# Anchor attention with each head padded to 64 rows, in a fused video adapter kernel

## The chip, the cores and the metric

The kernel runs on one core of one Trainium2 chip. The metric is device time of one execution in microseconds (us), as the median of several runs. TensorE (PE in the profile) multiplies matrices, VectorE (DVE), ScalarE (ACT) and GpSimd (POOL) do the elementwise work, SyncE (SP) issues the transfers. Each engine runs its own program, and they meet at semaphores alone. All data is fp32.

## The reference, cut to what matters

The input is 16 clips of 16 frames of 196 patches (14 x 14) with 768 channels, and one class token a frame. It is projected to 192 channels (`ph`), and three branches are made of that: a 3 x 3 depthwise convolution per frame (`local`), a convolution over time of the frame differences `delta` with a small MLP (`transition`), and attention over "anchors". The three are normalized, weighted by a gate for each clip, added, projected back to 768 channels and added to the input. The anchor branch is what changes:

```
sal = abs(delta).mean(-1)
_, idx = top_k(sal, 8)                        # 8 patches a frame
anchor = (ph + delta)[bi, ti, idx]            # 16 clips x 16 frames x 8 x 192
tok = anchor.transpose(0, 2, 1, 3).reshape(b * 8, t, 192)
q, k_, v = split(tok @ attn_in_w.T + attn_in_b, 3)   # 4 heads of 48
att = softmax(einsum('bhqd,bhkd->bhqk', q, k_) / sqrt(48))
out = einsum('bhqk,bhkd->bhqd', att, v)       # heads joined to 192
out = (out @ attn_out_w.T + attn_out_b) @ aproj_w.T + aproj_b
anchor_map = zeros_like(ph).at[bi, ti, idx].add(out); anchor_map = layernorm(anchor_map)
```

The gate of a clip needs the mean of the anchors' output, so that a clip's fused output can only be made once its 16 frames are through the first half.

## The kernel before, in words

A clip has eight pairs of frames, and the unit of work is a pair: 2 x 196 = 392 columns. For pair `s` TensorE runs `down` (six blocks of 128 input channels, two matmuls each, line 363), and for pair `s - 1` `local` (line 378), `hidden` (three blocks, line 398) and `transition` (three blocks, line 409). `stats` (line 421) sums squares for the layer norms, `salience` (line 386) sums the absolute deltas over channels, and `up_block` (line 428) projects a pair of the clip before back to 768 channels. An fp32 matmul shows in the trace as two passes, each with its weight load.

The attention of a clip is one chain for all 16 x 8 = 128 tokens, with a mask that lets a token see only tokens of its own anchor rank. It is spread over the first pair of the next clip (`first_pair` on every engine); the loop `other_pairs` runs pairs 1 to 7. For the last clip there is no next one, and its chain runs at the end with what is left. Each engine's order of work is written out by hand, and `CHAIN` lists the steps of the chain per engine: a step's place in the list is the count that others wait for. `link` makes VectorE wait for each of its own steps of the chain.

TensorE's steps are `heads` (q and k of each head: 2 x 4 x 2 matmuls of 48 weight columns on 128 tokens, line 455, banks 4 and 5), `values` (line 462, into bank 4 once q is taken from it), `scores` (line 468, contraction over 48 rows), `turn` (transposes the probabilities, line 475), `mix` (line 481, 48 weight columns), `attn_out` (two halves x four heads, contraction over 48, line 489), then `anchors`, `mean_gate1`, `gate2` and `anchor_var`. In `first_pair`:

```
down_blocks(s, (0, 1, 2, 3)); stats(s - 2); heads(c); down_blocks(s, (4, 5))
values(c); scores(c); local(s - 1); hidden(s - 1, (0, 1)); salience(s); hidden(s - 1, (2,))
turn(c); transition(s - 1, (0,)); mix(c); transition(s - 1, (1,)); attn_out(c)
transition(s - 1, (2,)); chain_end(c, with_up)
```

VectorE runs taps of the convolution (line 1003) and of the convolution in time (`tconv`, lines 981 and 985), then `take_heads` (q and k with their bias, line 1072), `newton_start` (line 1046), `delta` (line 955), the last taps, `softmax_top` (line 1078 on), `anchor_source` (line 964), `softmax_end`, `take_turned` (ST, line 1095), `newton_end` (lines 1051 to 1056), `take_mixed` (OH, line 1100), `topk` (line 1024), and then `chain_end` with `take_projected` (line 1105).

ScalarE runs `take_ph` (PH, line 654, once `down` is done), `conv_gelus` (line 702, `local` needs it), `take_values` (VV, line 728), `tconv_gelu_of` (line 678, `hidden` needs it), `take_abs`, `attn_exp` (line 732), `take_local` (line 669), and `hidden_gelus` (line 685, `transition` needs them). A change between functions loads a table. GpSimd adds the halves of absolute deltas and squares, gathers the tokens (line 857) and adds the anchors' result to the fused output (line 867).

At the start SyncE issues nine loads of weights. TensorE and VectorE wait for all of them (`wts_loaded`, lines 335 and 933) before they fold weights together; only after that do the first pairs begin, since TensorE lets the loads of `XA` go when it has issued the setup.

## Time and profile before

| | |
|---|---|
| median of 3 runs | 4304.74 us (4292.5 to 4306.11) |
| profiled execution | span 4295.7 us; the page gives no other time of it |
| TensorE's mean granted clock | 0.963 |
| VectorE, ScalarE, GpSimd | busy 81%, 50%, 49% |
| DMA | 109 GB/s over the span, 33.2% of 16 engines |

The span runs from the first to the last instruction on the core. "Busy" is the share of it in which the engine ran at least one instruction; matmuls are pipelined, so that one pass begins before the one ahead has ended, and the distance of two starts tells more than the duration of one. The granted clock is a share of TensorE's full 2.4 GHz. In a timeline a line merges several instructions of a kind; the number in brackets is the engine's idle time ahead of it, with what it waited for.

### The profile page before, as it was taken

How to read it: one execution, taken by the hardware profiler on the slowest of the kernel's cores; microseconds unless marked ns; L12 is line 12 of the kernel's file. 1: busy time of each engine (PE TensorE's matmuls, PEld its weight loads, DVE VectorE, ACT ScalarE, POOL GpSimd, SP SyncE). 2: the span in 40 equal slices, each digit the busy share in tenths (PEclk: the TensorE clock that was granted, in tenths of full speed). 3: DMA queues.
4: the chain of work that ended last, by engine and by line, in shares of the span. 5: the costliest groups of instructions: out<-in, count | busy, mean ns of one | idle time of the engine just before them, and what ended most of it. 6: DMA issues, size and time to landing. Idle time of an engine off the chain costs nothing. (4 is left out here: it accounts for less than half of the span.)

```text
span 4295.7 us, 80750 instructions
## 1 busy us (share of the span) xinstructions
PE 4080.5 (95%) x13092; PEld 2164.3 (50%) x13092; DVE 3479.3 (81%) x6739; ACT 2128.7 (50%) x3353; POOL 2099.2 (49%) x4616
## 2 busy tenths in 40 slices
PE   6889999999999999999999999999999999999988
PEld 3345555555455555555555555554555555555554
DVE  5768878787887878888788888878888788887865
ACT  2445545454554545555455454545545455454541
POOL 3325446364553536546354454645545354553532
PEclk8889999999999999999999999999999999999989
DMA  3114333242332323324232332324333233332415
GB/s 92 44 30 133 107 107 123 96 132 81 130 129 96 113 100 129 112 97 132 98 117 96 124 121 96 125 88 132 118 102 129 91 117 107 124 123 85 129 68 200
DMA packets 112190, 469.69 MB, mean 109 GB/s; under 512 B 12752, under 2 KB 12880, under 8 KB 111936
## 3 DMA queue, kind: packets, MB, share of 16 engines
q1 hardware_dynamic: 112032, 468.33, 33.2%
q14 instruction: 150, 1.23, 0.1%
q8 instruction: 8, 0.13, 0.0%
HBM read 313.36 MB, written 154.93 MB: 109 GB/s over the span
## 5 line engine op out<-in xcount | busy, mean ns | idle before, releaser
L428 PE MATMUL PS<-FU,W 96*128 (+1 forms) x3072 | 1138.9, 509 | 57.0 <-POOL FU L867 40.5
L1003 DVE SCALAR_TENSOR_TENSOR CV<-PH,VA,CV 96x406 f32<-96x406 f32 x2048 | 1151.3, 632 | 5.1 <-issue 3.1
L363 PE MATMUL PS<-XA,WD 128*96 128x392 f32 x3072 | 1097.9, 496 | 0.6 <-ACT W1P L646 0.6
L857 POOL COPY G<-PD (+1 forms) x2048 | 753.8, 415 | 496.1 <-issue 483.8
L867 POOL TENSOR_TENSOR FU<-FU,Z (+1 forms) x2048 | 568.1, 304 | 814.2 <-issue 465.8
L428 PEld LDWEIGHTS PS<-FU,W 96*128 96x128 f32 x3072 | 594.7, 196 | 524.5 <-issue 134.7
L363 PEld LDWEIGHTS PS<-XA,WD 128*96 128x96 f32 x3072 | 503.2, 164 | 510.1 <-issue 478.6
L1017 DVE SCALAR_TENSOR_TENSOR XC<-PS,VP,XC 128x392 f32<-128x392 f32 x744 | 454.1, 622 | 286.6 <-PE PS L428 283.8
L398 PE MATMUL PS<-TV,W1P 96*128 96x392 f32 x1536 | 583.3, 517 | 18.0 <-ACT TV L678 18.0
L409 PE MATMUL PS<-H,W 128*96 128x392 f32 x1536 | 543.8, 501 | 0.0
L714 ACT ACT_TABLE_LOAD x128 | 164.2, 1283 | 645.3 <-PE PS L421 645.1
L398 PEld LDWEIGHTS PS<-TV,W1P 96*128 96x128 f32 x1536 | 288.5, 195 | 302.0 <-issue 158.3
L839 POOL TENSOR_TENSOR ADS<-AD 96x392 f32<-96x392 f32 x128 | 133.4, 1042 | 621.9 <-ACT AD L662 588.9
L844 POOL TENSOR_TENSOR SQS<-SQ 96x392 f32<-96x392 f32 x256 | 326.2, 1274 | 224.8 <-ACT SQ L674 158.1
L691 ACT ACTIVATE NRM<-PS,VA 96x392 f32 (+1 forms) x256 | 135.5, 578 | 519.3 <-PE PS L409 519.3
L409 PEld LDWEIGHTS PS<-H,W 128*96 128x96 f32 x1536 | 250.3, 165 | 247.6 <-issue 212.2
L378 PE MATMUL PS<-GL,W 96*96 96x392 f32 x1024 | 363.2, 498 | 10.0 <-ACT GL L702 10.0
L685 ACT ACTIVATE H<-PS,VP 128x392 f32<-128x392 f32 x384 | 219.8, 581 | 255.2 <-PE PS L398 255.0
L873 POOL TENSOR_TENSOR NRM<-NRM,RY 96x784 f32 (+1 forms) x128 | 323.2, 2525 | 15.2 <-DVE RY L1053 15.2
L985 DVE SCALAR_TENSOR_TENSOR TV<-DL,VA,TV 96x392 f32<-96x392 f32 x512 | 297.8, 621 | 0.0
L678 ACT ACTIVATE TV<-TV 96x784 f32<-96x784 f32 x128 | 109.8, 858 | 309.5 <-DVE TV L985 309.5
L378 PEld LDWEIGHTS PS<-GL,W 96*96 96x96 f32 x1024 | 167.0, 164 | 177.1 <-issue 157.8
(129 smaller groups left out, 4289.9 us busy)
## 6 DMA issues: line engine op xcount, KB each, us to landing
XA<-xp SPq DMA_DIRECT2D x264, 588.0 KB, 3.7
XC<-xp SPq DMA_DIRECT2D x248, 588.0 KB, 4.2
out<-XC SPq DMA_DIRECT2D x248, 588.0 KB, 3.1
out<-XA SPq DMA_DIRECT2D x8, 588.0 KB, 3.0
W<-w SPq DMA_DIRECT2D x1, 2016.0 KB, 13.2
XA<-xcls SPq DMA_DIRECT2D x1, 768.0 KB, 4.4
outcls<-XA SPq DMA_DIRECT2D x1, 768.0 KB, 3.3
WD<-wdown SPq DMA_DIRECT2D x1, 576.0 KB, 4.3
```

The lines of the kernel that those rows point to most:

```text
L363: mm = nc.tensor.matmul(PS[0:HA, m, 0:PT], WD[:, k, HA * m:HA * m + HA], XA[:, k, :], start=(k == 0), stop=(k == KC - 1))
L378: mm = nc.tensor.matmul(PS[0:HA, 2 + m, 0:PT], LPW[:, h, HA * m:HA * m + HA], GL[:, h, :], start=(h == 0), stop=(h == 1))
L398: mm = nc.tensor.matmul(PS[:, (0, 1, 6)[m], 0:PT], W1P[:, h, 128 * m:128 * m + 128], TV[:, h, :], start=(h == 0), stop=(h == 1))
L409: mm = nc.tensor.matmul(PS[0:HA, 2 + m, 0:PT], W2[:, k, HA * m:HA * m + HA], H1[:, k, :], start=(k == 0), stop=(k == KH - 1))
L428: mm = nc.tensor.matmul(PS[:, bank + m % 2, 0:PT], UP[:, h, 128 * m:128 * m + 128], FU[:, k & 1, h, :], start=(h == 0), stop=(h == 1))
L844: nc.gpsimd.tensor_tensor(SQS[:, n, :], SQ[:, 0, :], SQ[:, 1, :], ALU.add).then_inc(sq_summed, 1)
L857: last = nc.gpsimd.tensor_copy(G[:, b & 1, :, ds((2 * j + f) * TOPK + r, 1)], PD[:, s & 1, :, ds(token + f * HW, 1)])
L867: last = nc.gpsimd.tensor_tensor(at, at, Z[:, :, ds((2 * j + f) * TOPK + r, 1)], ALU.add)
L873: nc.gpsimd.tensor_tensor(at, at, RY[:, 1:2, :].to_broadcast([HA, 2, PT]), ALU.mult).then_inc(normed_trans, 1)
L985: tap = v.scalar_tensor_tensor(out=TV[:, h, :], in0=src, scalar=TDW[:, h, k:k + 1], in1=TV[:, h, :], op0=ALU.mult, op1=ALU.add)
L1003: tap = v.scalar_tensor_tensor(out=dst, in0=src, scalar=LDW[:, h, k:k + 1], in1=dst, op0=ALU.mult, op1=ALU.add)
L1017: v.scalar_tensor_tensor(out=place[:, m, :], in0=PS[:, bank + m % 2, 0:PT], scalar=VP[:, KH + m:KH + m + 1], in1=place[:, m, :], op0=ALU.a ...
```

## The change

A head's 48 rows are padded to 64, so that two heads fill 128 rows: heads 0 and 2 lie in rows 0 to 47 of the two "slots", heads 1 and 3 in rows 64 to 111 (`side` 0 and 1). The weights of q, k and v move from `W` into a tile `AIN` with zeros in the padding; `AOUT` and `VH` (the heads' biases) take the same layout. The zeros are set by GpSimd, and SyncE waits for that before it issues the five loads into these tiles, after the seven others.

- `heads` has a matmul for two heads: 8 in place of 16, with 128 weight columns.
- `take_heads` and `take_mixed` take 128 x 256 elements in place of 48 x 512.
- `scores` contracts over 64 rows, the two sides in the upper and lower half of the array and in banks 4 and 5; the mask step is split by bank into `masked0` and `masked1`.
- `values` writes 256 columns instead of 192. Bank 4 now holds scores, so it runs after `masked0`, behind `hidden(s - 1, (0, 1))`; on ScalarE `take_values` moves from ahead of `tconv_gelu_of` to behind `attn_exp`.
- `mix` writes the two sides to the two halves of the partitions of bank 5.
- `attn_out` contracts over both heads of a slot: 4 matmuls in place of 8.

```diff
--- before.py
+++ after.py
@@ -31,6 +31,8 @@
...
+HW64 = 64
+HPAD = HEADS * HW64
 V96 = {}
@@ -41,19 +43,20 @@
...
 _at = 0
-for _name, _n in (("lpw", 2 * A), ("up", 2 * C), ("attn_in", 2 * 3 * A), ("aproj", 2 * A),
-                  ("gate1", 4 * A), ("gate2", 2 * 3 * A)):
+for _name, _n in (("lpw", 2 * A), ("up", 2 * C), ("aproj", 2 * A),
+                  ("gate1", 4 * A), ("gate2", 2 * 3 * A), ("attn_in", 2 * 3 * A)):
     W96[_name] = (_at, _n)
...
 NW96 = _at
+NW = NW96 - 2 * 3 * A
 NSETUP = 2 * A + 2 * HID
...
 CHAIN = {
-    "pe": ["qk", "v", "scores", "turned", "mixed", "out", "anchor", "mean_gate1", "gate2", "var"],
-    "act": ["v", "exp", "square", "gelu", "gate_exp", "rsqrt", "rsqrt_sq"],
-    "dve": ["dp", "dp_scaled", "tok", "q", "k", "masked", "max", "shifted", "sum", "recip", "prob",
+    "pe": ["qk", "scores", "v", "turned", "mixed", "out", "anchor", "mean_gate1", "gate2", "var"],
+    "act": ["exp", "v", "square", "gelu", "gate_exp", "rsqrt", "rsqrt_sq"],
+    "dve": ["dp", "dp_scaled", "tok", "q", "k", "masked0", "masked1", "max", "shifted", "sum", "recip", "prob",
             "turned", "mixed", "out", "anchor", "ap", "ap_scaled", "centred", "gate1", "gate2",
@@ -77,12 +80,13 @@
...
         WD = sb("WD", [128, KC, A])
-        W = sb("W", [HA, NW96])
+        W = sb("W", [HA, NW])
+        AIN = sb("AIN", [HA, 2, 3 * HPAD])
         W1P = sb("W1P", [HA, 2, HID])
         W2 = sb("W2", [128, KH, A])
-        AOUT = sb("AOUT", [DH, HEADS, A])
+        AOUT = sb("AOUT", [128, 2, A])
         VA = sb("VA", [HA, NV96])
-        VH = sb("VH", [DH, 3, HEADS])
+        VH = sb("VH", [128, 3, 2])
         VP = sb("VP", [128, KH + 2 * KC])
@@ -98,7 +102,7 @@
...
-        LPW, UP, AIN = wt("lpw", A), wt("up", C), wt("attn_in", 3 * A)
+        LPW, UP = wt("lpw", A), wt("up", C)
         APR, GW1, GW2 = wt("aproj", A), wt("gate1", A), wt("gate2", 3 * A)
@@ -131,13 +135,13 @@
...
         TOK = sb("TOK", [HA, 2, NANC])
-        QH = sb("QH", [DH, HEADS, NANC])
-        KHD = sb("KHD", [DH, HEADS, NANC])
-        VV = sb("VV", [NANC, A])
+        QH = sb("QH", [128, 2, NANC])
+        KHD = sb("KHD", [128, 2, NANC])
+        VV = sb("VV", [NANC, HPAD])
         S = sb("S", [NANC, HEADS, NANC])
...
         SM = sb("SM", [NANC, 3, HEADS])
-        OH = sb("OH", [DH, HEADS, NANC])
+        OH = sb("OH", [128, 2, NANC])
         A1 = sb("A1", [HA, 2, NANC])
@@ -160,6 +164,7 @@
...
         holds = sem("holds")
+        padding_zero = sem("padding_zero")
         setup_pe = sem("setup_pe")
@@ -213,7 +218,7 @@
...
-        WEIGHT_LOADS = 10
+        WEIGHT_LOADS = 13
@@ -251,10 +256,21 @@
...
                 sp.sem_inc(stored_xa[h], 16)
-            for dst, src in ((WD[:], wdown), (W[:], w96), (XC[0:HA].rearrange("p k n -> p (k n)")[:, 0:NSETUP], wsetup),
-                             (W2[:], w2), (AOUT[:], aout), (VA[:], v96), (VH[:], v48), (VP[:], v128),
+            for dst, src in ((WD[:], wdown), (W[:], w96[:, 0:NW]), (XC[0:HA].rearrange("p k n -> p (k n)")[:, 0:NSETUP], wsetup),
+                             (W2[:], w2), (VA[:], v96), (VP[:], v128),
                              (CST[:], consts)):
                 sp.dma_start(dst, src).then_inc(wts_loaded, 16)
+
+            sp.wait_ge(padding_zero, 3)
+            sp.dma_start(AIN[:].rearrange("p h (q d) -> p (h q) d", d=HW64)[:, :, 0:DH],
+                         w96[:, NW:NW96].rearrange("p (q d) -> p q d", d=DH)).then_inc(wts_loaded, 16)
+            for side in range(2):
+                at = slice(HW64 * side, HW64 * side + DH)
+                heads_here = aout.rearrange("p (slot side) n -> p slot side n", side=2)[:, :, side, :]
+                sp.dma_start(AOUT[at], heads_here).then_inc(wts_loaded, 16)
+                bias_here = v48.rearrange("p part (slot side) -> p part slot side", side=2)[:, :, :, side]
+                with nc.allow_non_contiguous_dma(reason="192 bytes of bias"):
+                    sp.dma_start(VH[at], bias_here).then_inc(wts_loaded, 16)
@@ -449,23 +465,28 @@
...
                 for part in range(2):
-                    for hd in range(HEADS):
-                        col = part * A + hd * DH
+                    for slot in range(2):
+                        col = part * HPAD + slot * 128
                         for h in range(2):
-                            mm = nc.tensor.matmul(PS[0:DH, 4 + part, hd * NANC:(hd + 1) * NANC], AIN[:, h, col:col + DH],
+                            mm = nc.tensor.matmul(PS[:, 4 + part, slot * NANC:(slot + 1) * NANC], AIN[:, h, col:col + 128],
                                                   TOK[:, h, :], start=(h == 0), stop=(h == 1))
...
-            def values(c):
-                pe.wait_ge(chain_dve, after("dve", c, "q"))
-                for h in range(2):
-                    mm = nc.tensor.matmul(PS[:, 4, 0:A], TOK[:, h, :], AIN[:, h, 2 * A:3 * A], start=(h == 0), stop=(h == 1))
-                mm.then_inc(chain_pe, 1)
-
             def scores(c):
                 pe.wait_ge(chain_dve, after("dve", c, "k"))
-                for hd in range(HEADS):
-                    mm = nc.tensor.matmul(PS[:, 5, hd * NANC:(hd + 1) * NANC], QH[:, hd, :], KHD[:, hd, :], start=True, stop=True)
+                for slot in range(2):
+                    for side in range(2):
+                        at = slice(HW64 * side, HW64 * side + HW64)
+                        mm = nc.tensor.matmul(PS[:, 4 + side, slot * NANC:(slot + 1) * NANC], QH[at, slot, :],
+                                              KHD[at, slot, :], start=True, stop=True)
+                mm.then_inc(chain_pe, 1)
+
+            def values(c):
+
+                pe.wait_ge(chain_dve, after("dve", c, "masked0"))
+                for h in range(2):
+                    mm = nc.tensor.matmul(PS[:, 4, 0:HPAD], TOK[:, h, :], AIN[:, h, 2 * HPAD:3 * HPAD],
+                                          start=(h == 0), stop=(h == 1))
                 mm.then_inc(chain_pe, 1)
@@ -477,17 +498,21 @@
...
                 pe.wait_ge(chain_dve, after("dve", c, "turned"))
-                for hd in range(HEADS):
-                    mm = nc.tensor.matmul(PS[0:DH, 5, hd * NANC:(hd + 1) * NANC], VV[:, hd * DH:(hd + 1) * DH], ST[:, hd, :],
-                                          start=True, stop=True)
+                pe.wait_ge(chain_dve, after("dve", c, "masked1"))
+                for slot in range(2):
+                    for side in range(2):
+                        at = slice(HW64 * side, HW64 * side + HW64)
+                        col = (2 * slot + side) * HW64
+                        mm = nc.tensor.matmul(PS[at, 5, slot * NANC:(slot + 1) * NANC], VV[:, col:col + HW64],
+                                              ST[:, 2 * side + slot, :], start=True, stop=True)
                 mm.then_inc(chain_pe, 1)
...
                 for m in range(2):
-                    for hd in range(HEADS):
-                        mm = nc.tensor.matmul(PS[0:HA, 4, m * NANC:(m + 1) * NANC], AOUT[:, hd, HA * m:HA * m + HA],
-                                              OH[:, hd, :], start=(hd == 0), stop=(hd == HEADS - 1))
+                    for slot in range(2):
+                        mm = nc.tensor.matmul(PS[0:HA, 4, m * NANC:(m + 1) * NANC], AOUT[:, slot, HA * m:HA * m + HA],
+                                              OH[:, slot, :], start=(slot == 0), stop=(slot == 1))
                 mm.then_inc(chain_pe, 1)
@@ -551,10 +576,10 @@
...
                 down_blocks(s, (4, 5))
-                values(c)
                 scores(c)
...
                 hidden(s - 1, (0, 1))
+                values(c)
                 salience(s)
@@ -600,9 +625,9 @@
...
             heads(c)
-            values(c)
             scores(c)
             stats(s - 2, False)
+            values(c)
             turn(c)
@@ -725,7 +750,7 @@
...
                 act.wait_ge(chain_pe, after("pe", c, "v"))
-                nc.scalar.activation(VV[:], PS[:, 4, 0:A], ACT.Identity).then_inc(chain_act, 1)
+                nc.scalar.activation(VV[:], PS[:, 4, 0:HPAD], ACT.Identity).then_inc(chain_act, 1)
@@ -755,10 +780,10 @@
...
                 conv_gelus(s - 1)
-                take_values(c)
                 tconv_gelu_of(s - 1)
...
                 attn_exp(c)
+                take_values(c)
                 take_local(s - 1, PAIRS - 1)
@@ -803,8 +828,8 @@
...
             s, c = NPAIR, B - 1
+            attn_exp(c)
             take_values(c)
-            attn_exp(c)
             rsqrts(s - 2)
@@ -829,6 +854,8 @@
...
             pool.memset(DL[:, :, T + 1, :], 0.0).then_inc(consts_set, 1)
+            for pad in (AIN, AOUT, VH):
+                pool.memset(pad[:], 0.0).then_inc(padding_zero, 1)
             for done in (gathered, sq_summed, scattered, normed_trans):
@@ -1069,16 +1096,18 @@
...
                 for part, dst, step in ((0, QH, "q"), (1, KHD, "k")):
-                    link(v.tensor_tensor(dst[:], PS[0:DH, 4 + part, 0:HEADS * NANC].rearrange("p (h n) -> p h n", h=HEADS),
-                                         VH[:, part, :].unsqueeze(2).to_broadcast([DH, HEADS, NANC]), ALU.add), c, step)
+                    link(v.tensor_tensor(dst[:], PS[:, 4 + part, 0:2 * NANC].rearrange("p (h n) -> p h n", h=2),
+                                         VH[:, part, :].unsqueeze(2).to_broadcast([128, 2, NANC]), ALU.add), c, step)
...
                 dve.wait_ge(chain_pe, after("pe", c, "scores"))
-                link(v.scalar_tensor_tensor(out=S[:], in0=PS[:, 5, 0:HEADS * NANC].rearrange("p (h n) -> p h n", h=HEADS),
-                                            scalar=float(DH) ** -0.5,
-                                            in1=MASK.unsqueeze(1).to_broadcast([NANC, HEADS, NANC]),
-                                            op0=ALU.mult, op1=ALU.add), c, "masked")
+                for side in range(2):
+                    link(v.scalar_tensor_tensor(out=S[:, 2 * side:2 * side + 2, :],
+                                                in0=PS[:, 4 + side, 0:2 * NANC].rearrange("p (h n) -> p h n", h=2),
+                                                scalar=float(DH) ** -0.5,
+                                                in1=MASK.unsqueeze(1).to_broadcast([NANC, 2, NANC]),
+                                                op0=ALU.mult, op1=ALU.add), c, f"masked{side}")
                 link(v.tensor_reduce(SM[:, 0, :], S[:], AX.X, ALU.max), c, "max")
@@ -1097,8 +1126,8 @@
...
                 dve.wait_ge(chain_pe, after("pe", c, "mixed"))
-                link(v.tensor_tensor(OH[:], PS[0:DH, 5, 0:HEADS * NANC].rearrange("p (h n) -> p h n", h=HEADS),
-                                     VH[:, 2, :].unsqueeze(2).to_broadcast([DH, HEADS, NANC]), ALU.add), c, "mixed")
+                link(v.tensor_tensor(OH[:], PS[:, 5, 0:2 * NANC].rearrange("p (h n) -> p h n", h=2),
+                                     VH[:, 2, :].unsqueeze(2).to_broadcast([128, 2, NANC]), ALU.add), c, "mixed")
```

## Rows read from the trace of the kernel before

**Rows 1.** Busy time of each engine, of the page.

```profile
PE 4080.5 (95%) x13092; PEld 2164.3 (50%) x13092; DVE 3479.3 (81%) x6739; ACT 2128.7 (50%) x3353; POOL 2099.2 (49%) x4616
```

**Rows 2.** Stretches: us, busy us (instructions) of each engine, clock, DMA share, GB/s.

```profile
2556.13:2585.06 28.93, 28.68 (x87) 14.63 (x86) 25.82 (x51) 15.94 (x25) 16.98 (x36) 1.00 0.39 125
2585.06:2634.74 49.68, 45.79 (x216) 28.24 (x215) 35.49 (x78) 23.93 (x39) 14.25 (x38) 0.97 0.11 37
```

**Rows 3.** Timeline of TensorE, one first pair: start, us, what, count, idle before.

```profile
2592.89 0.89 PE L421 MATMUL PS<-SQS,ONES 96*96 96x392 f32 x2 [1.72 <-POOL SQS L844]
2593.71 3.69 PE L455 MATMUL PS<-TOK,W 96*48 96x128 f32 x32
2597.33 2.87 PE L363 MATMUL PS<-XA,WD 128*96 128x392 f32 x8
2600.04 0.81 PE L462 MATMUL PS<-W,TOK 96*128 96x192 f32 x4
2600.79 1.16 PE L468 MATMUL PS<-KHD,QH 48*128 48x128 f32 x8
2602.38 2.87 PE L378 MATMUL PS<-GL,W 96*96 96x392 f32 x8 [0.44 <-ACT GL L702]
2605.09 2.80 PE L398 MATMUL PS<-TV,W1P 96*128 96x392 f32 x8
...
2609.98 0.60 PE L475 MATMUL PS<-CST,S 128*128 128x128 f32 x4
2610.42 1.48 PE L409 MATMUL PS<-H,W 128*96 128x392 f32 x4
2611.83 1.07 PE L481 MATMUL PS<-ST,VV 128*48 128x128 f32 x8
...
2615.29 1.98 PE L489 MATMUL PS<-OH,AOUT 48*96 48x128 f32 x16 [0.90 <-DVE OH L1100]
```

**Rows 4.** Stretches of 6.4 us from the heads' start, first low one.

```profile
257.81:264.21 6.40, 6.40 (x35) 5.68 (x36) 6.37 (x13) 0.00 (x0) 0.00 (x0) 0.70 0.01 3
```

**Rows 5.** Timeline of ScalarE, the first pair of rows 3.

```profile
2600.35 1.06 ACT L654 ACTIVATE PH<-PS,VA 96x392 f32<-96x392 f32 x2 [1.80 <-PE PS L363]
...
2603.59 0.86 ACT L678 ACTIVATE TV<-TV 96x784 f32<-96x784 f32 x1 [1.12 <-DVE TV L985]
...
2607.32 0.80 ACT L669 ACTIVATE NRM<-PS 96x784 f32<-96x784 f32 x1
...
2609.43 1.54 ACT L685 ACTIVATE H<-PS,VP 128x392 f32<-128x392 f32 x3
```

**Rows 6.** Timeline of VectorE, the first pair of rows 3.

```profile
2598.64 0.68 DVE L1072 TENSOR_TENSOR QH<-PS,VH 48x512 f32<-48x512 f32 x1
...
2600.07 1.03 DVE L1046 SCALAR_TENSOR_TENSOR RT<-PS,EPSC,RT 96x784 f32<-96x784 f32 x1
2601.45 1.04 DVE L955 TENSOR_TENSOR DL<-PH 96x392 f32<-96x392 f32 x2 [0.35 <-ACT PH L654]
...
2611.95 1.69 DVE L1053 TENSOR_TENSOR RY<-RY,RT 96x784 f32<-96x784 f32 x1
```

**Rows 7.** Timeline of TensorE and VectorE, the last clip's attention.

```profile
4141.41 5.91 PE L455 MATMUL PS<-TOK,W 96*48 96x128 f32 x32 [7.65 <-DVE TOK L1067]
...
4164.35 0.42 DVE L1105 TENSOR_TENSOR A<-PS,VA 96x256 f32<-96x256 f32 x1 [0.38 <-PE PS L489]
```

**Rows 8.** Timeline of TensorE, a first pair with a low clock.

```profile
2332.47 5.36 PE L455 MATMUL PS<-TOK,W 96*48 96x128 f32 x32
...
2355.72 2.12 PE L489 MATMUL PS<-OH,AOUT 48*96 48x128 f32 x16 [0.90 <-DVE OH L1100]
```

**Rows 9.** Timeline of TensorE, the start of the kernel.

```profile
18.74 4.77 PE L340 MATMUL PS<-XC 96*96 96x384 f32 x8 [18.74 <-DMA CST<-consts]
```

**Rows 10.** DMA queue, 16:17 and 17:18 us: packets, MB, engines' share.

```profile
q1 hardware_dynamic: 404, 0.26, 117.5%
...
q1 hardware_dynamic: 152, 0.08, 64.7%
```

## The prediction

> **What bounds the kernel now.** The first view is the page's list of busy shares: TensorE is busy 95% of the span, VectorE 81%, nothing else over half [rows 1]. So I look for what TensorE streams and where it stands still. The stretches view splits a clip: a pair in the middle of a clip takes 28.93 us, of which TensorE is busy 28.68, and no attention work lies in it; the first pair of a clip, which carries the attention of the clip before, takes 49.68 us with 45.79 busy [rows 2]. The change can pay in this first pair alone: 15 such stages (clips 0 to 14), plus the attention of clip 15 at the end, where no next clip covers it.
>
> The timelines of one stage at full clock (heads at 2593.71 us; below, t is counted from there) show the order. TensorE waits 1.72 us for GpSimd's sum of squares, streams the q and k matmuls (t 0 to 3.62), two blocks of the down projection (to 6.33), values (to 7.08) and scores, waits 0.44 for ScalarE's gelu, runs local (t 8.67) and hidden (11.38), turns the probabilities (16.27), and starts transition at 16.71; before attn_out (21.58) it waits 0.90 for VectorE's copy of the mix [rows 3]. From attn_out on, each step waits for the one before on another engine, so what attn_out gains reaches the end of the stage.
>
> The clock is the second thing. In the first 6.4 us after the heads start, the granted clock was 1.00 in six of the 15 stages and 0.50 to 0.73 in nine, [rows 4] showing the first of the nine. These lie right behind the 1.72 us wait, which the change leaves. 1.00 is 2.4 GHz, 0.50 is 1.2 GHz.
>
> **The change part by part.** An fp32 matmul shows as two passes. In the heads 32 passes of 128 columns take 3.62 us, 0.113 each [rows 3].
>
> *Heads, 16 matmuls to 8.* 16 passes go: 16 x 0.113 = 1.81 us, whether 48 or 128 weight columns are loaded, since turn's loads are 128 wide and its passes run at 0.44 / 4 = 0.11 [rows 3]. Heads end at t 1.81, the down blocks (2.71) at 4.52, and ScalarE can take PH at about 4.85 instead of 6.64 [rows 3, 5].
>
> *q and k on VectorE.* 256 elements on 128 partitions instead of 512 on 48: 0.68 to 0.42 us each, the last taken from a copy of 256 with a broadcast bias [rows 6, 7]. But QH stands behind the temporal taps and starts at t 4.93 either way [rows 6], so k is ready at 5.8, not 6.3, and scores can't start at 4.52.
>
> *Scores and values change places.* Scores: 8 passes at t 5.86, 0.86 us one behind another, 0.43 if the two row tiles run side by side. Either way local waits for the gelu, which follows PH: 8.67 - 1.79 = 6.88. The difference of 0.43 is hidden there. A new standstill of 1.2 us ahead of scores and 0.1 to 0.6 behind takes the place of 0.44: this is what is late next. Delta on VectorE comes behind newton's first step, at t 6.87 instead of 7.74, so the temporal gelu ends at 9.87 instead of 10.74 [rows 5, 6] and hidden starts at 10.0 (before 11.38), 0.4 behind the end of local (9.59).
>
> *Values behind hidden.* 4 passes of 256 columns instead of 192: 4 x 0.213 = 0.85 us instead of 0.75. They end at t 13.6; turn then starts at 15.8 (before 16.27). ScalarE's copy of v now stands behind exp, with take_local, a table load and the three hidden gelus queued behind it. Before, local was copied at 13.61 and the first gelu came at 15.72, 2.11 later [rows 5]; now v is copied at 13.85 to 14.25 (256 columns, about 0.40), so the first gelu comes at about 16.3 and transition starts at 16.95, 0.24 later than before. Most of the gain so far ends here.
>
> *Masking in two halves.* Two operations of about 0.45 replace one of 0.68: +0.2 us, spent while TensorE runs local and hidden. Cost nothing there; if that cover went, 0.2.
>
> *Mix and attn_out.* ST follows turn, so VectorE begins newton's end 0.5 earlier; OH costs 0.42 instead of 0.68. Newton's multiplication took 1.69 us here beside GpSimd's sum [rows 6]; I count nothing for that. So OH is ready 0.5 + 0.26 = 0.76 earlier, and attn_out moves from 21.58 to about 20.7: 0.85, if transition's first block and mix (0.43 to 0.86 by tiles) end by then, which they do at 20.1 to 20.5. Then attn_out has 8 passes instead of 16: 8 x 0.12 = 0.95 us, from 16 in 1.98 [rows 3]. One stage at full clock: 0.85 + 0.95 = 1.8 us.
>
> In the stages with a low clock the heads took 5.36 us and attn_out began at t 23.25 [rows 8]. There the removed passes are worth up to twice as much; PH and everything through hidden comes 1.9 earlier, without the 0.4 wait for the temporal gelu. Transition comes 0.35 earlier, turn 1.05; attn_out by 1.05 + 0.26 and the uncontended multiplication, about 1.6, at the end of transition's second block. With its own 0.95: 2.55 us.
>
> Array modes are the place for a rule that speaks against this change. The trace has small-tile groups already: mix, 48 columns wide, starts 1.41 us behind the start of a 4-pass transition block whose passes need 1.31 [rows 3], so a change costs 0.1 us. The Trainium skill, "TensorEngine Tiling (Array Packing)", "Key Properties", says that a change of tiling mode drains the engine. By the rule alone four changes cost extra in each stage; by the row 4 x 0.1 x 15 = 6 us, and the kernel before pays most of that too. I count 2 us in all.
>
> *The load of the weights.* The padded attention weights come last in 2304 pieces of 192 bytes, behind a wait for three more memsets on GpSimd, with AOUT and the biases in some 670 pieces. SP stands in that wait until about 5.2 us; the loads of XA behind it wait for TensorE's setup anyway. The whole kernel starts when the last weight has landed, 18.74 us [rows 9]. Lower bound 0: the bytes are the same. For small pieces: in one of the last stretches 404 packets moved in 1 us, in the next 152 [rows 10]. At 404, 2304 pieces take 5.7 us against 2.0 for the same 432 KB at the start's mean rate (3.6 MB in some 17 us), and the rest 1.5 more: +5. At 152 it would be +17. The engines were full in the first of the two (share 117.5%) and running out in the second (64.7%), so I take the first, and +4 as setup overlaps a little.
>
> *The last clip.* Nothing covers it: heads ran 5.91 us, and afterwards VectorE waits for TensorE at each step [rows 7]. Heads -2.3, q and k -0.5, values out of the way of scores -0.85 + the second mask 0.2, mix and OH -0.5. At attn_out the filler taps on VectorE run on, and VectorE waited only 0.38 more [rows 7], so 16 passes less 8 bring just that. About -4 us.
>
> **Sum.** Six stages x 1.8 + nine x 2.55 = 10.8 + 23.0 = 33.8; less 2 for modes; the last clip 4; the load of weights -4. Net 32 us. The page gives the profiled execution's span alone, 4295.7 us; the median of the runs is 4304.74, 9.0 above it, and the runs lie 13.6 apart. I put the net on the median: 4304.7 - 32 = 4273 us.
>
> **Rivals.**
> 1. *The clock comes back around attn_out.* Stage 8, low at the heads, also waits 0.90 ahead of attn_out, and its 16 passes there took 2.12 us against 1.98 [rows 3, 8]: the clock fell again in them, and near that place in seven stages. With a wait of 0 to 0.25 and half the passes it may stay up: at most 7 x 1.7 (the price of a low stretch, rival 3) = 12 us more, 4261; if more heads too run at full clock, 4250. Against: two new standstills, below.
> 2. *ScalarE keeps the gain.* The copy of v waits behind hidden, and attn_out starts no earlier than now. Then only its own passes are saved: 15 x 0.95 = 14 us, 4 from the end, less up to 17 for the load: 4290 to 4304. For it: transition comes 0.24 late in my own schedule at full clock. Against: OH follows turn on VectorE, and turn does not wait for the gelus.
> 3. *The new standstills drop the clock: slower.* The 1.3 to 1.8 us ahead of local and the 0.7 between turn and transition are of the size of the 1.72 behind which nine stages ran low. A low stretch cost 1.7 us (heads 5.36 against 3.69). One more of them per stage leaves a gain of about 0.3 to 0.6; from two in each stage it decides: 3.4 - 2.25 = 1.15 x 15 = 17 us, plus 4 for the load, minus 4: about 4322. Against: scores now lie in the middle of the first of the two, and the second is short.
> 4. *The tiles don't run side by side.* Then scores and mix take 0.86 each. Both are covered, so the time is that of the forecast, 4273 to 4278.
>
> **How the numbers follow.** Three tenths of a per cent (13 us) is about what the measurement can tell from none. The forecast, rival 4 with it: 0.50 (4256 to 4291). Rival 1: 0.15. Rival 2: 0.22, most of it within 13 us of now. Rival 3: 0.13, of which 0.02 stays within. Faster 0.66, same 0.22, slower 0.12. Range 4246 to 4304, which leaves out rival 3 and a small part of 1 and 2 (about 2 in 10); it takes in the bounds of the mode changes and the load of weights but for the +17 together with rival 2.
>
> **What would show it.** Right: heads in about 1.8 us at full clock, q and k 0.42 each, scores waiting for k at t 5.9, local at 6.9, the first hidden gelu at 16.3, attn_out in under 1 us at about 20.7, and stages shorter by 1.8 to 2.6; first setup matmul at 22 to 24 us. Wrong: attn_out at 21.5 or later, more stretches at 1.2 GHz between scores and transition, or a setup that starts past 30 us.

## The result and the profile after

The changed kernel took 4262.5 us (median of four runs, 4256.05 to 4270.94), the kernel before on the same chip 4301.07 (4292.5 to 4306.11): a ratio of 0.9908, with a 95% interval of 0.989 to 0.9927. The predicted time was 4273, 10.5 us above. The profiled execution took 4261.68 us; its span is 36.0 shorter than that of before.

Below, t is again the time from a stage's heads. The busy shares of the page, answering [rows 1], and the view of clocks (span, mean granted clock):

```profile
PE 4021.7 (94%) x12708; PEld 2106.4 (49%) x12708; DVE 3467.9 (81%) x6755; ACT 2131.6 (50%) x3353; POOL 2091.7 (49%) x4619
...
core 0: 4259.7 us, clock 0.965
```

TensorE does 384 instructions less: 24 in each of 16 stages. The clock hardly moved. There are two levels only, so the time at 1.2 GHz is the span x 2 x (1 - clock), some 300 us; the clock's records add up to 300.2 (before 315.9). This is called the low time below. A stage ran low at the heads when its granted clock was under 1.00 in the first 6.4 us from them; a full-clock stage had 1.00 up to its anchors. Stretches of the stage of clip 5, with the pair ahead of it, as in [rows 2] (us, busy us of each engine, clock, DMA share, GB/s):

```profile
1509.26:1538.16 28.90, 28.65 (x87) 14.60 (x86) 25.79 (x51) 15.94 (x25) 16.95 (x36) 1.00 0.39 125
1538.16:1585.97 47.81, 42.87 (x191) 24.78 (x190) 34.76 (x79) 24.04 (x39) 14.46 (x38) 0.96 0.12 38
```

The ordinary pair is what it was, the first pair of a clip 1.87 us shorter. The timeline of TensorE in a full-clock stage after (clip 10; start, us, what, count, idle before), answering [rows 3]:

```profile
2825.15 0.89 PE L437 MATMUL PS<-SQS,ONES 96*96 96x392 f32 x2 [1.75 <-POOL SQS L871]
2825.88 1.95 PE L471 MATMUL PS<-TOK,AIN 96*128 96x128 f32 x16
...
2831.83 0.72 PE L480 MATMUL PS<-KHD,QH 64*128 64x128 f32 x8 [1.37 <-DVE KHD L1099]
2832.73 2.87 PE L394 MATMUL PS<-GL,W 96*96 96x392 f32 x8 [0.18 <-ACT GL L727]
2835.99 2.87 PE L414 MATMUL PS<-TV,W1P 96*128 96x392 f32 x8 [0.40 <-ACT TV L703]
...
2841.83 0.60 PE L496 MATMUL PS<-CST,S 128*128 128x128 f32 x4
2842.81 1.56 PE L425 MATMUL PS<-H,W 128*96 128x392 f32 x4 [0.38 <-ACT H L710]
2844.30 0.66 PE L506 MATMUL PS<-ST,VV 128*64 128x128 f32 x8
...
2846.86 1.11 PE L514 MATMUL PS<-OH,AOUT 128*96 128x128 f32 x8 [0.41 <-DVE OH L1129]
2847.81 1.48 PE L425 MATMUL PS<-H,W 128*96 128x392 f32 x4
2849.38 1.11 PE L522 MATMUL PS<-A,W 96*96 96x128 f32 x8
```

Every wait of the forecast's schedule stands here: scores wait for k (1.37), local for the gelu (0.18), hidden for the temporal gelu (0.40), transition for the hidden gelu (0.38). Scores run in 0.72 us and mix in 0.66, where before they took 1.16 and 1.07 for as many passes: the tiles run side by side.

VectorE in the same stage, answering [rows 6]:

```profile
2844.80 1.67 DVE L1083 TENSOR_TENSOR NRM<-NRM,RY 96x784 f32<-96x784 f32 x1
2846.39 0.41 DVE L1129 TENSOR_TENSOR OH<-PS,VH 128x256 f32<-128x256 f32 x1
...
2848.80 0.16 DVE L1057 COPY IDX<-IDN 1x16 uint32 x1 [0.23 <-DVE IDN L1055]
2848.91 0.42 DVE L1134 TENSOR_TENSOR A<-PS,VA 96x256 f32<-96x256 f32 x1
```

A, which takes attn_out's result, stands behind the top-k search that ends with IDX. And the timeline of TensorE of a stage with a low clock (clip 9), with the stretch of its local and hidden, answering [rows 8] and [rows 4]:

```profile
2569.31 3.51 PE L471 MATMUL PS<-TOK,AIN 96*128 96x128 f32 x16
...
2577.63 3.82 PE L394 MATMUL PS<-GL,W 96*96 96x392 f32 x8 [1.52 <-ACT GL L727]
2581.24 3.58 PE L414 MATMUL PS<-TV,W1P 96*128 96x392 f32 x8
...
2592.82 1.11 PE L514 MATMUL PS<-OH,AOUT 128*96 128x128 f32 x8 [0.41 <-DVE OH L1129]
```

```profile
2579.00:2583.00 4.00, 4.00 (x8) 2.01 (x7) 3.77 (x7) 3.64 (x7) 1.14 (x1) 0.57 0.00 0
```

The clock was low at the heads (16 passes in 3.51 us), back in scores, and low again in local and hidden, behind the new 1.52 us wait. Twelve of 15 stages ran low at the heads (nine before), four a second time here. But the low heads cost less: on average a stage with low heads reached anchors 1.40 us behind a full-clock one (24.90 against 23.50), before 3.54 (28.43 against 24.89).

The start, answering [rows 9] and [rows 10]: TensorE's first matmul, and the loads' queue from 15 to 16 us.

```profile
19.56 5.43 PE L356 MATMUL PS<-XC 96*96 96x384 f32 x8 [19.56 <-DMA VH<-v]
...
q1 hardware_dynamic: 830, 0.16, 149.4%
```

The small pieces moved at 830 a microsecond, twice the 404 that I had assumed: the load cost 0.8 us. The last clip, answering [rows 7]:

```profile
4110.80 3.75 PE L471 MATMUL PS<-TOK,AIN 96*128 96x128 f32 x16 [7.64 <-DVE TOK L1094]
...
4129.68 0.41 DVE L1134 TENSOR_TENSOR A<-PS,VA 96x256 f32<-96x256 f32 x1
```

A starts 18.88 us behind the heads; before it was 22.94 [rows 7]. So where did 36.0 us go? The heads of clip 0 start 3.2 later (261.05 against 257.81). Of this 0.8 is the load; the rest is not shown to come of the change, since in the six runs below that run the same program up to there (the first four, fill_scores and early_out) these heads start anywhere from 258.14 to 260.51. From heads to heads a clip takes 256.65 us instead of 258.91: 15 x 2.26 = 33.9 saved. And 5.4 are saved from the last heads to the end.

### The profile page after: what moved, and what is told of

The parts are those of the page before. It is cut to its first block and busy times, and to the rows that moved or that the text cites. A ratio compares the mean times of both kernels' runs of the same rounds, so it can differ in the third digit from the quotient of the medians.

```text
span 4259.7 us, 80034 instructions
## 1 busy us (share of the span) xinstructions
PE 4021.7 (94%) x12708; PEld 2106.4 (49%) x12708; DVE 3467.9 (81%) x6755; ACT 2131.6 (50%) x3353; POOL 2091.7 (49%) x4619
## 3 DMA queue, kind: packets, MB, share of 16 engines
q1 hardware_dynamic: 115056, 468.33, 33.9%
## 5 line engine op out<-in xcount | busy, mean ns | idle before, releaser
L894 POOL TENSOR_TENSOR FU<-FU,Z (+1 forms) x2048 | 559.3, 300 | 792.5 <-issue 470.9
```

The source lines that it names most:

```text
L894: last = nc.gpsimd.tensor_tensor(at, at, Z[:, :, ds((2 * j + f) * TOPK + r, 1)], ALU.add)
```

## The experiments

The theory: the gain is fewer passes and shorter waits on the chain to anchors. The rival: it is mostly the clock, which stays low for a shorter time. Each edit is against the changed kernel unless said. Ratios are to the kernel before; the changed kernel's own interval is 0.989 to 0.9927. Those of heads_twice, out_twice, tiles_twice, values_early, fill_scores, fill_stats and early_out overlap it: there the difference of the medians is not clear of noise, and the reading rests on the stages of one profiled execution each.

**Heads twice** (heads_twice).

```diff
-                        for h in range(2):
+                        for h in (0, 1, 0, 1):
```

> The changed kernel with each of its eight heads matmuls run twice (the second pass writes the same sums again), so that heads has the 32 passes of the kernel before; the layout, the order and everything else stay. Theory (the saving in heads moves PH, local and the temporal gelu, and most of it reaches the end of the stage): at full clock local comes 1.8 us later (t 8.7), turn at about 17.2 instead of 15.95, attn_out about 1.2 later; with low-clock stages longer by up to 2.5; the last clip about 2 later. Total +20 to +32 us on the changed kernel, 4283 to 4295. Rival (the order of ScalarE and VectorE keeps what heads saves, and only attn_out's own passes reach the end): at most +8 us, 4263 to 4271.

4273.24 us (ratio 0.9939, 0.9917 to 0.9961): 11 more than the changed kernel, between the two. Its full-clock stages are later about as the theory has it, by 1.06 at attn_out; here the start of one:

```profile
3593.94 3.73 PE L471 MATMUL PS<-TOK,AIN 96*128 96x128 f32 x32
3597.51 2.80 PE L379 MATMUL PS<-XA,WD 128*96 128x392 f32 x8
3600.24 0.71 PE L480 MATMUL PS<-KHD,QH 64*128 64x128 f32 x8
3602.48 2.87 PE L394 MATMUL PS<-GL,W 96*96 96x392 f32 x8 [1.53 <-ACT GL L727]
```

But eight of its 15 stages ran the heads at full clock, where the changed kernel had three, and its low time was 252.0 us instead of 300.2, which pays for a part of the passes. That the passes held the clock up is not shown: in clips 1 to 14 its low stretches at the heads begin from 0.95 us ahead of them to 0.01 behind their start, before a doubled pass could matter.

**Attn_out twice** (out_twice).

```diff
-                    for slot in range(2):
+                    for slot in (0, 1, 0, 1):
```

> The changed kernel with each of the four attn_out matmuls run twice, so that attn_out has the 16 passes of the kernel before. Theory (from attn_out on the stage is one chain, and its saved passes are worth their length): +0.8 to 0.95 us in each of 15 stages, nothing in the last clip, where VectorE's taps run beside it: +12 to +15 us, 4275 to 4278; the clock may fall in the second half of more stages, then up to +22. Rival (the step after it, the anchors, waits for VectorE's top-k in any case): at most +4 us.

4275.35 us (0.9934, 0.9918 to 0.9951): 12.9 more, in the theory's range. One stage:

```profile
3378.14 1.99 PE L514 MATMUL PS<-OH,AOUT 128*96 128x128 f32 x16 [0.41 <-DVE OH L1129]
3379.97 1.48 PE L425 MATMUL PS<-H,W 128*96 128x392 f32 x4
3381.28 1.04 PE L522 MATMUL PS<-A,W 96*96 96x128 f32 x8
```

Anchors now follow transition's last block without a gap, 3.14 us behind attn_out; in the changed kernel they come 2.52 behind it. So the eight passes, 0.88 us (1.83 against 0.95 to transition's block), were worth 0.62 of the path: in the changed kernel it is A, 2.05 us behind attn_out's start in both, that anchors wait for, and top-k in front of A on VectorE kept the rest. 15 x 0.62 is 9.3 us, less than the theory has and more than the rival; that the median falls in the theory's range is no proof of it.

**Scores and mix twice** (tiles_twice). The same edit in `scores` and `mix`.

> The changed kernel with the matmuls of scores and of mix each run twice, so that each takes about as long as its two tiles one behind another would (0.86 us instead of 0.43). Theory (both are covered, scores by the wait for the gelu ahead of local and for the temporal gelu ahead of hidden, mix by attn_out's wait for VectorE): no change, 4262 within 5 us, and the idle time ahead of local, hidden and attn_out shrinks by what is added; the clock would fall less often around local. Rival (the tiles side by side are part of the gain): 2 x 0.43 x 15 = +13 us and more.

4266.61 us (0.9914, 0.9895 to 0.9932), 4 more, of which the last clip, where nothing covers them, has 1.7 up to its anchors (t 21.06 against 19.35). In its full-clock stage:

```profile
2835.32 1.16 PE L480 MATMUL PS<-KHD,QH 64*128 64x128 f32 x16 [1.37 <-DVE KHD L1099]
...
2847.79 1.09 PE L506 MATMUL PS<-ST,VV 128*64 128x128 f32 x16
...
2850.35 1.11 PE L514 MATMUL PS<-OH,AOUT 128*96 128x128 f32 x8
```

Heads are at 2829.37, attn_out at t 20.98 as in the changed kernel: the passes went into the waits. Sixteen tile passes last as long as the eight one behind another did before.

**Values straight behind local** (values_early). This takes the copy of v out of the way of the hidden gelus.

```diff
-                hidden(s - 1, (0, 1))
                 values(c)
+                hidden(s - 1, (0, 1))
```

> The changed kernel with values moved on TensorE from behind hidden (0, 1) to directly behind local, where TensorE stands 0.4 us at full clock; ScalarE's order stays. Theory (ScalarE's copy of v held take_local, the table load and the gelus, which made transition late): ScalarE copies v right behind exp, the first hidden gelu comes about 0.9 earlier, the 0.4 wait ahead of transition goes, transition starts about 0.9 earlier, turn 0.4; but attn_out moves only with turn, by 0.3 to 0.5 (VectorE's copy, newton's end and OH follow turn): -4 to -8 us on the changed kernel, 4254 to 4258. Rival (attn_out is held by the gelus through transition's second block): the full 0.9 x 15 = -13 us. Second rival (turn does not move, as prob on VectorE is late): 0.

4257.9 us (0.9895, 0.9879 to 0.9912), 4.6 less. In a full-clock stage (heads at 2825.23):

```profile
2840.54 0.60 PE L496 MATMUL PS<-CST,S 128*128 128x128 f32 x4
2841.01 1.56 PE L425 MATMUL PS<-H,W 128*96 128x392 f32 x4
...
2845.57 1.11 PE L514 MATMUL PS<-OH,AOUT 128*96 128x128 f32 x8 [0.94 <-DVE OH L1129]
```

Transition starts 1.15 earlier, attn_out only 0.64 (t 20.34): it waits 0.94 for VectorE. The 0.64 is what turn gained (t 15.31 against 15.95): values now runs in TensorE's wait ahead of hidden, and OH follows turn on VectorE. What ScalarE gave transition ends in the wait for VectorE, so ScalarE was not what held attn_out. Fifteen times 0.64 is 9.6, of which half arrived; the low time was 316.5.

**Two filler matmuls ahead of scores** (fill_scores), whose result nothing reads, in the new wait for k.

```diff
+                    nc.tensor.matmul(PS[0:HA, 2, 0:HID], LPW[:, 0, 0:HA], W1P[:, 0, :], start=True, stop=True)
```

> The changed kernel with two extra matmuls of 384 columns (four passes, 1.28 us at full clock, into a bank that local overwrites; their sums go nowhere) ahead of scores, where TensorE waits 1.37 us for k. Nothing else moves. Theory (the new standstill ahead of scores and local is what dropped the clock at t 10 in four of the 15 profiled stages): no low stretch begins between t 7 and t 17 in any stage; local, turn and attn_out stay where they were at full clock; 4 x 1.5 = -6 us, 4257, if the other low stretches stay as they are. Rival (those low stretches have another cause): some remain between t 7 and 17; time 4262 to 4268.

4261.02 us (0.991, 0.9886 to 0.9934): no change. No low stretch begins between t 7 and 17 in any of the 15 stages, where the changed kernel had four (tiles_twice, whose doubled scores fill a part of the same waits, has none either). So rival 3's mechanism is real, and was mended, but the low time in all is 307.1, no less than without the fillers. Where it came back is not shown: beyond t 46 it is 47.5 us instead of 36.6, but out_twice, without fillers, has 54.6 there.

**Two filler matmuls between the stats matmuls** (fill_stats), in the wait for GpSimd ahead of the heads (1.75 us).

> The changed kernel with the same two extra matmuls between the two matmuls of stats in the first pair of a clip, where TensorE waits 1.75 us for GpSimd's sum, ahead of the heads. Theory (that wait, which the change left, is what the low clock of 12 of 15 profiled stages at the heads lies behind): the heads run in 1.8 us at full clock in all or nearly all stages, local at t 6.9 instead of 8.4; 12 x 1.5 = -18 us, 4244 to 4250, if the low stretches further back stay. Rival (the low stretches only move on to the next standstill, ahead of scores and local or at the gate's one-column matmuls): as many low microseconds in total, 4258 to 4266.

4255.88 us (0.9901, 0.9877 to 0.9924), 6.6 less. The wait is cut to 0.45 and the heads ran at full clock in 14 of 15 stages:

```profile
1032.20 0.90 PE L444 MATMUL PS<-SQS,ONES 96*96 96x392 f32 x2 [0.45 <-POOL SQS L878]
1032.93 1.95 PE L478 MATMUL PS<-TOK,AIN 96*128 96x128 f32 x16
```

So that wait was what the clock fell in. Anchors come at 23.50 in 11 stages, on average 0.87 earlier; in three of the other four the clock fell at t 7.6 instead, behind the wait for k. Of the 13 us half arrived. The low time beyond t 46 rose from 36.6 to 56.6, but with 54.6 in out_twice the fillers are not shown to be the cause.

**The kernel before with the same fillers** (before_fill), to set the change against itself at equal clock at the heads.

> The kernel before, with the same two filler matmuls between the stats matmuls of the stage behind that held the clock at the heads in the changed kernel (fill_stats: 4255.88 us). It sets the change against itself at about equal clock at the heads. Theory (the change's gain is fewer passes and shorter waits, 1.4 us a stage by the anchors, 15 times, and 5 us in the last clip): 15 to 28 us above fill_stats, 4270 to 4284 us. Rival (the gain of the change is mainly that the clock stayed low for a shorter time at the heads): within 10 us of fill_stats, 4250 to 4266 us.

4283.83 us (0.9972, 0.996 to 0.9984): 28.0 above fill_stats, and the intervals lie apart. This is the upper end of what the theory said; the rival, which had at most 10, is out as the main cause. One stage:

```profile
2837.09 3.69 PE L462 MATMUL PS<-TOK,W 96*48 96x128 f32 x32
...
2858.66 2.12 PE L496 MATMUL PS<-OH,AOUT 48*96 48x128 f32 x16 [0.96 <-DVE OH L1107]
2860.71 2.93 PE L409 MATMUL PS<-H,W 128*96 128x392 f32 x4
```

With full clock at the heads, the clock now fell behind attn_out's 0.96 wait (transition's block 2.93 us for 1.48) in nine of 15 stages; in fill_stats and in the changed kernel in none. That is rival 1's mechanism: with 0.41 of wait and half the passes the clock stays up.

**The path to anchors on VectorE cut as well** (early_out). Values straight behind local, OH ahead of the newton result NRM, and A ahead of top-k.

```diff
-                newton_end(s - 2, PAIRS - 2)
+                newton_mul(s - 2)
...
+                newton_norm(s - 2, PAIRS - 2)
+                take_projected(c, 4, A1, "out_b", "out")
```

> values directly behind local, and on VectorE OH taken ahead of newton's last multiplication (NRM), and attn_out's result (A) ahead of the top-k. Theory (what sets attn_out is VectorE's order: turn, ST, newton, OH; what sets the anchors is the top-k): attn_out right behind transition's second block at t 19.2 at full clock instead of 20.98, the anchors at 21.4 instead of 23.5, and the rest of the stage 2.0 earlier: 15 x 2.0 = -30 us on the changed kernel, 4230 to 4240; with low stretches as before. Rival (the first-pair chain is held behind the anchors by something else, ScalarE's copies of transition or GpSimd's gather that now comes behind the later top-k): at most -10 us, 4250 or more.

4272.45 us (0.9936, 0.9914 to 0.9958): 10 slower than the changed kernel. Yet its one stage at full clock (heads at 777.56) is 2.07 us earlier at anchors (t 21.44):

```profile
796.81 1.04 PE L514 MATMUL PS<-OH,AOUT 128*96 128x128 f32 x8
797.68 1.48 PE L425 MATMUL PS<-H,W 128*96 128x392 f32 x4
799.00 1.04 PE L522 MATMUL PS<-A,W 96*96 96x128 f32 x8
```

The other 14 ran low, seven of them again in local and values. Even so anchors come at t 24.40 on average, against 24.62 in the changed kernel; the time is lost behind them, where the low time between t 26 and 46 is 136.7 us instead of 86.3 (348.0 instead of 300.2 in all). Why it grew there is not shown; with fillers it did not:

**The same with both pairs of fillers** (early_fill).

> early_out with both fillers. Theory (the waits and the clock are separate costs): early_out's time less another 15 to 20 us, 4212 to 4225, with the heads at full clock in nearly all stages. Rival (the low stretches move on): no faster than early_out.

4222.62 us (0.982, 0.9798 to 0.9842): 50 below the same order without fillers. Its heads and anchors in one stage:

```profile
2803.21 1.95 PE L478 MATMUL PS<-TOK,AIN 96*128 96x128 f32 x16
...
2824.64 1.04 PE L529 MATMUL PS<-A,W 96*96 96x128 f32 x8
```

Anchors are at t 21.43, in all of stages 1 to 14. Against fill_stats that is 2.07 a stage, 31 us by 15 stages; measured were 33.3 by the medians, and 15 x 1.97 = 29.6 from heads to heads in the profiles. At full clock nearly the whole step arrives; the low time between t 26 and 46 is 86.8.

**Three fillers more** (early_fill2), in the second pair of each clip, in the wait for GpSimd's scatter. The edit is against early_fill.

```diff
+                        pe.wait_ge(resid, KC * k + 2)
+                        for _ in range(fill):
```

> early_fill with three filler matmuls more in every stage, in the second pair, where TensorE waits some 2.2 us for GpSimd's scatter, ahead of a stretch that was at 1.2 GHz in many stages (42.9 us in all between 26 and 46 us behind the heads). Theory (the clock is lost in that wait, and the stage is late for it): the low time there falls below 10 us, and the run is 8 to 20 us shorter than early_fill, 4203 to 4215 us. Rival (the clock falls later instead, or what ends the stage isn't TensorE there): within 5 us of 4222.6 us.

4204.83 us (0.9785, 0.9772 to 0.9798), 17.8 less, as the theory has it; 2.3 of it lie ahead of the first heads (256.07 against 258.40), where nothing was changed. The fillers and the up block behind them, which had waited 2.63 us in early_fill:

```profile
2830.77 2.10 PE L610 MATMUL PS<-W1P,W 96*96 96x384 f32 x6
2833.32 1.58 PE L451 MATMUL PS<-FU,W 96*128 96x392 f32 x4 [0.45 <-POOL FU L910]
```

The low time beyond t 46 fell from 42.9 to 12.2. (The expectation places these 42.9 us between 26 and 46, and had less than 10 left.) The run is 2.2% faster than the kernel before and 1.4% faster than the changed kernel.

**Up block 2 between the halves of the second gate's one-column matmuls** (early_fill3). The edit is against early_fill2.

```diff
+                    if q == 3 and between:
+                        between()
```

> early_fill2 with up block 2 of the stage moved ahead, between the two halves of the second gate's one-column matmuls, a stretch that was at 1.2 GHz for 86.8 us in all. Theory (wide matmuls among the one-column ones hold the clock): low time there falls by more than half, and the run is 10 to 30 us shorter than early_fill2. Rival (the gate's chain ends the stage there, and is put off by the block, 1.3 us a stage): 5 to 20 us longer than early_fill2.

4243.73 us (0.9876, 0.9862 to 0.9891), 38.9 more: both were wrong. The stretches of 2 us behind the gate of one stage (stretch, length, busy us of TensorE first; the clock is the third number from the end), of early_fill2 and then of early_fill3:

```profile
2817.00:2819.00 2.00, 2.00 (x13) 2.00 (x13) 0.58 (x2) 0.00 (x0) 1.68 (x9) 0.50 0.00 0
2819.00:2821.00 2.00, 2.00 (x5) 1.16 (x5) 1.38 (x7) 0.98 (x2) 0.56 (x1) 0.50 0.00 0
```

```profile
2848.60:2850.60 2.00, 2.00 (x19) 1.72 (x18) 0.39 (x2) 0.00 (x0) 1.89 (x9) 1.00 0.00 0
...
2852.60:2854.60 2.00, 0.47 (x2) 0.33 (x3) 1.73 (x7) 1.96 (x5) 0.00 (x0) 1.00 0.02 4
...
2856.60:2858.60 2.00, 1.81 (x3) 1.17 (x4) 1.74 (x4) 0.59 (x1) 0.51 (x4) 0.50 0.00 0
```

The block did hold the clock through the gate, as the theory has it. But it was the work that had covered VectorE's steps behind the gate: TensorE then waited 2.15 us for a residual (XC) and was busy 0.47 of 2 us, the clock fell there, and the low time between t 26 and 46 rose from 83.4 to 154.6 us.

## Why the prediction came out, step by step

The sign and the size were right; two terms of the sum were mis-sized in opposite directions, and the load's was five times too large. The measured time is nearer to rival 1's 4261 than to the forecast's 4273, and the low clock below shows why. Of the 10.5 us to the measured time, 3.7 are the median of before, which was 4301.07 beside the changed kernel and 4304.74 in the runs that the forecast started from. A full-clock stage:

| t of | before | predicted | measured |
|---|---|---|---|
| heads end | 3.62 | 1.81 | 1.78 |
| scores | 7.08 | 5.86 | 5.95 |
| local | 8.67 | 6.88 | 6.85 |
| hidden | 11.38 | 10.0 | 10.11 |
| turn | 16.27 | 15.8 | 15.95 |
| first hidden gelu | 15.72 | 16.3 | 16.29 |
| transition | 16.71 | 16.95 | 16.93 |
| attn_out | 21.58 | 20.7 | 20.98 |
| anchors | 24.89 | not given | 23.50 |

*Right.* Everything up to transition is within 0.15 us: k at 5.8, the gain that ScalarE takes back with the copy of v (it is 0.38 us and was estimated at 0.40), the side-by-side tiles with nothing gained by them.

*Mis-sized: mix and attn_out.* Turn came 0.32 earlier, not 0.5, and OH is 0.27 shorter, so attn_out moved 0.60; the forecast's own steps gave 0.76, and it wrote 0.85. That nothing was counted for newton was right: beside GpSimd one of its two operations takes 1.67 us now as one took 1.69 before, the other 0.97. Then attn_out's passes gave 0.79 at anchors, not 0.95. The stage of [rows 3] goes on, on VectorE and on TensorE of the kernel before:

```profile
2617.35 0.42 DVE L1105 TENSOR_TENSOR A<-PS,VA 96x256 f32<-96x256 f32 x1
...
2618.60 1.04 PE L497 MATMUL PS<-A,W 96*96 96x128 f32 x8
```

A started 2.06 us behind attn_out's start even then and ended 0.42 later, at 2.48, while anchors came at 3.31: 0.83 of room. TensorE by itself would now come at 0.95 + 1.31 = 2.26 (eight passes and the block of transition), 1.05 earlier; so A is late next. This could have been read beforehand; my steps on VectorE ended at OH. At anchors a full-clock stage gains 0.60 + 0.79 = 1.39 instead of 1.8.

*Mis-sized: the low clock.* I kept the count of nine low stages, with 0.75 us more gain in each: 9 x 0.75 = 6.8 us. Measured by anchors, low heads cost 9 x 3.54 = 31.9 us before and 12 x 1.40 = 16.8 after: 15.1 us. The count rose, but the heads, half as long, were low for a shorter time: up to attn_out the low stages lost 23.8 us before and 16.9 after. These 6.9 us are close to the forecast's 6.8 by luck, as the count was another. The other 8.2 us come from behind attn_out, where seven stages before fell a second time and none does now: rival 1's mechanism, which the forecast's sum had at nothing. The two terms together: 15 x 1.39 + 15.1 = 36.0 us up to anchors, where the forecast had 33.8 less 2; 33.9 of them are left at the next heads. That the sum is close is in part because one error paid for the other.

*Wrong: the load of weights.* +4 was put down, +0.8 came. The 404 packets of [rows 10] carried 0.26 MB, some 640 bytes each, so theirs was not the rate of 192-byte pieces; in the new load 830 of these moved in a microsecond (0.16 MB).

*The last clip.* 4 predicted; up to A it gained 4.06, and 1.3 more behind it, where the low time differs.

*The array modes.* 2 us in all were counted, by the row of before. The doubled mix shows the size: eight more passes in two column tiles take 0.43 us, while the eight of the changed kernel took 0.58 from mix to transition (2844.30 to 2844.88), so 0.15 is left for a change of modes. By the same reckoning attn_out, whose shape in the array (128 x 96) is that of the blocks around it, leaves 0.07 (0.95 for eight passes, 0.88 for eight more). So 0.15 is an upper bound, and four changes a stage come to at most 0.6 us, a part of it inside waits. The Trainium skill, "TensorEngine Tiling (Array Packing)", "Key Properties", says that a change of tiling mode drains the engine; these traces are in line with that, with at most 0.15 us as its price at full clock.

*The rivals.* Rival 1 was half right: the clock does stay up behind attn_out, worth 8.2 us of the 12 that it had at most, though the heads ran low more often, not less. At equal clock at the heads (before_fill, fill_stats) the change is worth 28.0 us: 15 x 1.39 = 20.9 are the path; the rest is about what before_fill lost to the clock, with anchors 12.8 us late in sum over 15 stages (11.2 of it behind attn_out), against 3.8 in fill_stats. Rival 2's mechanism makes transition late (by 1.15 us, as values_early shows), but attn_out follows turn over VectorE, as the prediction's argument against it says. Rival 3 happened in four of 15 stages, which was also a sign of being wrong that the prediction named, at about 1.6 us each, far from the two in every stage from which it would decide. Rival 4 is out.

What stays open is what decides which stages run low, and why a wait mended alone gave half of its worth or nothing: the low time beyond t 46 differs as much among executions without fillers (36.6 to 54.6 us in the changed kernel and out_twice), and this was not tried by itself.

## What to carry to other kernels

Follow a gain through every engine to the step that ends the stage, and list what stands in front of that step on its own engine: here a top-k ahead of A kept a third of the saved passes. Where TensorE's granted clock falls in short waits, low stretches can eat what a shorter chain gains; fill the wait with matmuls that nothing reads, then cut (by the medians early_out was slower by 10 us alone, within the noise, and faster by 40 with fillers, well outside it). Work moved into such a wait from another one opens that one.

## What the runs showed of the hardware

- Matmuls on 64 rows or 64 columns of the array in two tiles ran side by side: 8 passes of 128 columns in 0.66 to 0.72 us, 16 in 1.09 to 1.16.
- 192-byte pieces moved at 830 a microsecond. The issue of AOUT right behind the 2304 pieces of AIN held SP for 10.00 us (5.29 to 15.29), where an issue ahead of them took 0.34 to 0.45.
- TensorE fell to 1.2 GHz behind waits of 0.9 to 1.75 us that stand among busy stretches, in some stages and not in others (12 of 15 behind the 1.75 us of the changed kernel); two matmuls of some 0.7 us each in such a wait kept it at 2.4 GHz in 14 of 15 stages.
- A kernel with more TensorE instructions can be faster: 12828 at 4222.62 us (early_fill) against 12708 at 4272.45 (early_out), which has the same order.
